# A post-norm transformer block with attention and a four-matrix FFN: one swish, one transpose, the last layer's lag, the last tile and the ramp's order moved

### What does this kernel compute?

```python
x = layernorm(x + attention(x, Wqkv, Wout))        # rotary q and k, softmax over a causal window of 128
h = silu((x @ w1.T) * s1) * ((x @ w2.T) * s2)      # 256 -> 1024, twice
h = gelu((h @ h1.T) * sh1)                         # 1024 -> 1024
h = gelu((h @ h2.T) * sh2)                         # 1024 -> 1024
x = layernorm(x + (h @ w3.T) * s3)                 # 1024 -> 256
```

### What was edited?

The tanh and swish of one GLU part (the fifth of a sequence) go from the end of their step to its head. The second turn of the normed rows goes ahead of a step's last FFN piece. In the ramp the transpose of the probabilities goes ahead of the weighing. The third layer runs three tiles behind instead of two, with four buffers for its operand instead of three; the output rows of each sequence move one tile later with it. The last tile of the last two products is made in two halves of 256 tokens, in a bank each, with two units of the third layer between the last tile's halves.

```diff
+MIDDLE = ("N",)
-SILU_STEP = {0: (0, 1), 1: (2, 3), 3: (4, 5), 4: (6, 7)}
+SILU_STEP = {0: (0, 1), 1: (2, 3), 3: (5,), 4: (6, 7)}
+SILU_EARLY = {3: (4,)}
-NH2 = 3
+NH2 = 4
+LAG_THIRD = 3
+HALVED = (TILES * PAIRS - QK - 1, TILES * PAIRS - 1)
...
 # TensorE, loop of steps
-                if LAG_WEIGH <= T < STEPS * NB + LAG_WEIGH:
+                b, f = divmod(T - FFN_AT, STEPS)
+                if LAG_WEIGH <= T < STEPS * NB + LAG_WEIGH and b >= 0:
                     weigh_behind(T - LAG_WEIGH)
                 if LAG_TURN <= T < STEPS * NB + LAG_TURN:
                     prob_transpose(T - LAG_TURN)
+                if LAG_WEIGH <= T and b < 0:
+                    weigh_behind(T - LAG_WEIGH)
                 for use in misc_uses(T, True):
                     misc(*use)
...
+                late = misc_uses(T, False)
+                for i in range(STEP_PIECES):
+                    if i == STEP_PIECES - 1 and 0 <= b < NB:
+                        for use in late:
+                            if use[0] in MIDDLE:
+                                misc(*use)
+                    if 0 <= b < NB:
+                        piece(b, STEP_PIECES * f + i)
+                for use in late:
+                    if not (0 <= b < NB and use[0] in MIDDLE):
+                        misc(*use)
...
 # TensorE, third layer and halved tile
                 for t in range(NT):
+                    if U == ROWS * PAIRS - 1 and t == 2:
+                        pe.wait_ge(h2_split, U + 2)
...
+            def halved_tile(G):
+
+                p, t = divmod(G, TILES)
+                o = t // QK
+                w = wc_hi_lo[G % NW]
+                pe.wait_ge(wc_in[G % NW], 16 * (G // NW + 1))
+                tile_free(p, o, QK - 1)
+                if o == 5:
+                    pe.wait_ge(y_sum, 2 * (NB - 2) + 1)
+                for half in range(2):
+                    tok = HALVES[half]
+                    for kk in range(QK):
+                        at = slice(kk * P, (kk + 1) * P)
+                        for n, (wt, a) in enumerate(passes(w[:, 0, at], w[:, 1, at],
+                                                           op_hi[(PRODUCTS * p + o) % NOP][:, kk, tok],
+                                                           op_lo[(PRODUCTS * p + o) % NOP][:, kk, tok])):
+                            mm = pe.matmul(ps_half[half][:, tok], wt, a, start=(o == 5 and kk == 0 and n == 0),
+                                           stop=(kk == QK - 1 and n == 2), skip_group_check=True)
+                    if o == 6 and half == 0:
+                        mm.then_inc(h2_mm, 1)
+                        third(ROWS * PAIRS - 4)
+                        third(ROWS * PAIRS - 3)
+                mm.then_inc(h2_mm, 1)
...
-                tile(G)
+                if G in HALVED:
+                    halved_tile(G)
+                else:
+                    tile(G)
                 if G == 2:
                     pe.wait_ge(w3_split, 1)
-                if G - 2 in units:
-                    third(units[G - 2])
-            for G in range(TILES * PAIRS - 2, TILES * PAIRS):
-                third(units[G])
+                if G - LAG_THIRD in units and G < TILES * PAIRS - 1:
+                    third(units[G - LAG_THIRD])
+            third(ROWS * PAIRS - 2)
+            third(ROWS * PAIRS - 1)
...
 # ScalarE, loop of steps: tanh of the fifth GLU part ahead of copy_scores
+                if b is not None:
+                    for m in SILU_EARLY.get(f, ()):
+                        gate_tanh(b, m)
                 if T < STEPS * NB and T % NT:
                     copy_scores(T)
...
 # VectorE, loop of steps: its swish ahead of merge
+                if b is not None:
+                    for m in SILU_EARLY.get(f, ()):
+                        swish(b, m)
                 if T < STEPS * NB:
                     merge(T)
...
 # VectorE, tiles: output rows one tile later (GpSimd and the stores likewise)
-                if t in (22, 23):
-                    out_rows(2 * p, t - 22)
+                if t in (23, 24):
+                    out_rows(2 * p, t - 23)
```

More of the change, by code:

```diff
@@ L317, in build @@
         y_s = sb("y_s", [P, NT, D])
-        assert cursor[0] <= zone_h0_end
+        assert cursor[0] <= zone_h0_end, (cursor[0], zone_h0_end)
         source = (r0, r1, r0, r4, r1, r2, r3)
@@ L328, in build @@
         ps_y = (banks[3:5], banks[5:7])
+        ps_half = (ps_tile[QK - 1], ps_y[0][0])
         N_CONST = 11
@@ L660, in _ @@
                     load_x1(2 * p)
-                if t == 26:
+                if t == 27:
                     results(2 * p)
                     load_x1(2 * p + 1)
-                if t == 6 and p > 0:
+                if t == 7 and p > 0:
                     results(2 * p - 1)
@@ L1104, in sum_gelu @@
                 m = u if u < KH else (QK + u - KH if u < KH + QK else u - KH - QK)
+                if U == ROWS * PAIRS - 1:
+                    for half in range(2):
+                        tok = HALVES[half]
+                        act.wait_ge(c_ready, 12 * PAIRS + half)
+                        act.activation(h2_s[U % NH2][:, tok], h2_s[U % NH2][:, tok], ACT.Gelu,
+                                       scale=sh2_s[:, m:m + 1]).then_inc(h2_ready, 1)
+                        act.wait_ge(h2_ready, U + 1 + half)
+                        act.wait_ge(w3_done, U - NH2 + 1)
+                        act.activation(h2_hi[U % NH2][:, tok], h2_s[U % NH2][:, tok], ACT.Copy).then_inc(h2_hi_ready, 1)
+                    return
                 act.wait_ge(c_ready, 12 * p + u - QK + 1)
@@ L1439, in tile_sum @@
                 dve.wait_ge(h2_mm, G + 1)
+                if G in HALVED:
+                    U = ROWS * p + t - 12
+                    dve.wait_ge(u3_ready, QK * p + m + 1)
+                    dve.wait_ge(h2_split, U - NH2 + 1)
+                    for half in range(2):
+                        tok = HALVES[half]
+                        if half == 1 and o == 6:
+                            dve.wait_ge(h2_mm, G + 2)
+                        op = dve.tensor_tensor(h2_s[U % NH2][:, tok], ps_half[half][:, tok],
+                                               (u3 if o == 5 else u2)[:, m, tok], ALU.add)
+                        if half == 1 or o == 6:
+                            op.then_inc(c_ready, 1)
+                        if half == 0 and o == 6:
+                            h2_bottom(U - 1)
+                            last_bottom(0)
+                    if o == 6:
+                        last_bottom(1)
+                    return
                 if o == 2:
@@ L1451, in tile_sum, with last_bottom @@
                                       ALU.add).then_inc(c_ready, 1)
+            def last_bottom(half):
+                U, tok = ROWS * PAIRS - 1, HALVES[half]
+                dve.wait_ge(h2_hi_ready, U + 1 + half)
+                dve.wait_ge(w3_done, U - NH2 + 1)
+                dve.tensor_tensor(h2_lo[U % NH2][:, tok], h2_s[U % NH2][:, tok], h2_hi[U % NH2][:, tok].bitcast(F32),
+                                  ALU.subtract).then_inc(h2_split, 1)
             def h2_bottom(U):
@@ L1462, in _ @@
                 p, t = divmod(G, TILES)
-                if G - 2 in units:
+                if G - 2 in units and G < TILES * PAIRS:
                     h2_bottom(units[G - 2])
@@ L1471, in _ @@
                     operand_bottom(K)
-                if t in (22, 23):
-                    out_rows(2 * p, t - 22)
[L1474 to L1479, removed]
+                if t in (23, 24):
+                    out_rows(2 * p, t - 23)
+                if t in (25, 26):
+                    normed(y_s, cmeanvar, t - 25, 2 * p, crstd_ready, y_ready)
+                if 0 < p < PAIRS and t in (3, 4):
+                    out_rows(2 * p - 1, t - 3)
+                if 0 < p < PAIRS and t in (5, 6):
+                    normed(y_s, cmeanvar, t - 5, 2 * p - 1, crstd_ready, y_ready)
             for pair in range(2):
@@ L1645, in _ @@
                     w_bottom(G + 5)
[L1646 to L1649, removed]
+                if t in (23, 24):
+                    inverse_deviation(2 * p, t - 23, cmeanvar, cmean_ready, crstd_step, crstd_ready)
+                if p > 0 and t in (3, 4):
+                    inverse_deviation(2 * p - 1, t - 3, cmeanvar, cmean_ready, crstd_step, crstd_ready)
             for pair in range(2):
```

### What does the profiler show before the change?

How to read it: one execution, slowest core, us unless ns; L and a number is a source line. 1 busy time by engine, 2 the same in 40 slices (tenths; PEclk the granted TensorE clock), 3 DMA queues, 4 the chain that set the end, 5 groups by cost and what they waited for, 6 DMA issues and landing times.

```text
span 1328.5 us, 21477 instructions
## 1 busy us (share of the span) xinstructions
PE 1254.5 (94%) x7116; PEld 988.9 (74%) x7116; DVE 805.8 (61%) x1495; ACT 647.4 (49%) x1855; POOL 535.9 (40%) x549
## 2 busy tenths in 40 slices
PE   5678989999999999999999999999999999999997
PEld 3446667777777777777777777788888888788886
DVE  4777745764764765675675672318767557557554
ACT  3664654644554554454464452247484274364332
POOL 2553664543452352353254471229644114104201
PEclk7768999999999999999999999999999999999999
DMA  5873599587579579578569977788795574574531
GB/s 140 253 207 80 180 283 317 175 253 251 190 215 297 171 201 314 175 202 298 189 193 303 326 248 246 278 302 306 267 388 177 192 265 162 184 276 159 160 109 48
DMA packets 111133, 298.31 MB, mean 225 GB/s; under 512 B 13552, under 2 KB 22384, under 8 KB 110896
## 3 DMA queue, kind: packets, MB, share of 16 engines
q1 hardware_dynamic: 110736, 296.55, 68.6%
q10 hardware_dynamic: 288, 0.39, 0.2%
HBM read 206.72 MB, written 81.00 MB: 217 GB/s over the span
## 4 chain that ended last, share of the span: by engine, by line
PE 76%; DVE 7%; issue 5%; POOL 4%; ACT 3%; DMA 3%; SPq 2%; DVEq 0%; ACTq 0%; POOLq 0%
PE bank L846 36%; PE bank L945 17%; PE bank L903 5%; PE bank L770 4%; PE bank L783 4%; PE bank L756 3%; PE bank L681 3%; PE bank L701 2%; DVE op_lo L1315 1%; PE bank L690 1%; POOL r L1576 1%; DMA ring_raw<-in_wffn 1%; DVE h_lo L1457 1%; ACT prob L995 1%; POOL r L1581 1%
## 5 line engine op out<-in xcount | busy, mean ns | idle before, releaser
L945 PE MATMUL bank<-op_hi,wc 128*128 128x512 f32 x896 | 286.8, 390 | 0.0
L1546 POOL TENSOR_TENSOR prob<-prob,inv 128x512 f32<-128x512 f32 x128 | 133.1, 1041 | 205.2 <-DVE inv L1243 205.2
L846 PE MATMUL bank<-h_hi,ring_hi 128*128 128x512 f32 x512 | 206.5, 403 | 5.2 <-POOL ring_lo L1519 4.7
L846 PE MATMUL bank<-h_hi,ring_lo 128*128 128x512 f32 x512 | 200.8, 392 | 0.0
L846 PE MATMUL bank<-h_lo,ring_hi 128*128 128x512 f32 x512 | 199.9, 390 | 0.0
L995 ACT ACTIVATE prob<-merged_s,low 128x128 f32<-128x128 f32 x512 | 198.3, 397 | 0.6 <-PE bank L770 0.5
L945 PEld LDWEIGHTS bank<-op_hi,wc 128*128 128x128 f32 x896 | 168.5, 188 | 33.9
L985 ACT ACTIVATE merged_s<-bank 128x256 f32<-128x256 f32 x192 | 63.1, 381 | 267.0 <-PE bank L756 266.7
L945 PE MATMUL bank<-op_lo,wc 128*128 128x512 f32 x448 | 175.0, 391 | 0.0
L1315 DVE TENSOR_TENSOR op_lo<-r,op_hi 128x512 fp32r<-128x512 f32 x112 | 97.0, 870 | 61.2 <-ACT op_hi L1074 60.9
L1219 DVE COPY_PREDICATED merged_s<-take_s,bank 128x256 f32<-128x256 uint8 x192 | 74.0, 439 | 95.8 <-ACT merged_s L985 94.6
(11 more groups left out here) (127 smaller groups left out, 2562.2 us busy)
## 6 DMA issues: line engine op xcount, KB each, us to landing
ring_hi<-w_hi_d SPq DMA_DIRECT2D x84, 512.0 KB, 5.4
ring_lo<-w_lo_d SPq DMA_DIRECT2D x84, 512.0 KB, 6.5
wc<-wc_d SPq DMA_DIRECT2D x84, 512.0 KB, 3.6
qk_s<-qk_d SPq DMA_DIRECT2D x124, 192.0 KB, 5.1
h_d<-h_s SPq DMA_DIRECT2D x64, 256.0 KB, 5.2
r<-h_d SPq DMA_DIRECT2D x64, 256.0 KB, 5.9
qk_d<-qk_hi SPq DMA_DIRECT2D x28, 512.0 KB, 6.6
wc_d<-wc SPq DMA_DIRECT2D x28, 512.0 KB, 6.1
```

The source lines that it names most:

```text
L846: mm = pe.matmul(acc[:, :], w, a, start=(first and n == 0), stop=(last and n == 2))
L945: mm = pe.matmul(ps_tile[m][:, :], wt, a, start=(o in OPENS and kk == 0 and n == 0), stop=(kk == QK - 1 and n == 2), skip_group_check=True)
L1546: pool.tensor_tensor(p[:], p[:], inv[T % 2][:].unsqueeze(2).broadcast_to([P, GH, P]), ALU.mult).then_inc(prob_ready, 1)
```

### How fast was the old version?

| what | before |
|---|---|
| time, median of 3 (range) | 1330.14 us (1329.58 to 1330.65) |
| profiled execution: its own time, its span | 1330.4 us, 1328.5 us |
| TensorE matmuls busy | 1254.5 us (94%) |
| VectorE, ScalarE, GpSimd busy | 805.8, 647.4, 535.9 us |
| TensorE busy in 0 to 130 us (the ramp) | 91.58 us, clock 0.74 |
| TensorE busy in 130 to 230 us | 93.26 us, clock 0.98 |
| TensorE busy in 230 to 785 us | 546.28 us, clock 1.00 |
| TensorE busy in 785 to 1330 us | 523.40 us, clock 0.99 |
| VectorE busy in 0 to 130 us | 90.58 us |
| the chain that ended last, by engine | TensorE 76%, VectorE 7%, issue 5%, GpSimd 4%, ScalarE 3%, DMA 3% |

### What did the forecast say?

TensorE was taken to bound the kernel, its matmuls busy 1254.5 of 1328.5 us. Terms 5 + 6 + 2.5 + 6 - 0.3 = 19.2 us, taken as 15 us, gave 1315 us, range 1308 to 1323 us.

### What happened to the run time?

Faster: a run takes 1.6% less time than it did.

| what | after |
|---|---|
| time, median of 4 (range) | 1308.84 us (1305.13 to 1310.84) |
| before, in the same session, median of 4 | 1330.39 us (1329.58 to 1330.96) |
| ratio, 95% interval | 0.9835 (0.9812 to 0.9858): by it 22.0 us less (18.9 to 25.0) |
| profiled execution: its own time, its span | 1305.13 us, 1303.3 us |
| TensorE matmuls busy | 1247.2 us (96%) |

The profiled execution of the changed kernel is the fastest of the four, 3.7 us under their median, so the two profiles differ by more (25.2 us of span) than the medians do. Over all sessions executions of the kernel before ran from 1326.8 to 1333.8 us.

A forecast was written before the change was run, and what follows sets the result against it.

The forecast's parts named there:

- 6 us for a third layer: Third layer one tile later: some 2.7 us more slack against waits of 7.8 us, longest 2.0; counted as 6 us.
- 2.5 for a turn: Turn ahead of the last piece: ScalarE and VectorE get a piece's time more for the split; 2.5 of 3.8 us.
- Five microseconds from the ramp: Ramp: transpose first takes 1.01 us out of a 3.66 us TensorE-VectorE loop; half of 10.7 us wait counted, 5 us.
- Six microseconds from the swish: Swish at its step's head: ready long before the piece that wants its bank; 6 of 7.8 us waited.
- The early swish could hold up the scores' merge and end near 1335 us: Slower case: probabilities 1.3 us late in eight sequences, full VectorE giving nothing back in the ramp; chance of slower 0.07.
- The halved tiles gain nothing and cost 0.3 us: Tail: last unit already starts almost as its split ends, about 0.2 us idle; 24 more, shorter matmuls cost about 0.3 us.
- 4 us taken off because some would return as waits one operation later: Whole kernel: some of the 19.2 us sum returns as waits one operation later, so 15 us was taken.

### Why was the prediction right, and which terms were off?

The forecast was 1315 us, with 1308 to 1323; the kernel took 1308.84 us, at the edge. At three of the four places the cause is the one named: TensorE's waits for the swish, for the split of the normed rows and for the third layer's operand went, and little came back. At the fourth, the ramp, the wait only changed its place. What the four parts gave alone adds up to the whole: 10.5 us (third layer a tile later) + 5.3 (early swish) + 4.9 (early turn) + 0.1 (ramp's order) = 20.8 us, against 22.0 us (18.9 to 25.0) measured for the change. The forecast's own sum, 19.2 us, was near that partly by luck: 5 us too many for the ramp stood against 7 too few for the third layer and the turn. The largest single part, and the main cause, is the third layer three tiles behind: alone it took the kernel to 1320.25 us, and the stretch from the first tile to the last matmul from 407.9 to 397.9 us.

- Each wait counted at what the trace lists, or less: too small. It counted 6 us for a third layer that waits 7.8 us, and 2.5 for a turn that is waited for 3.8 us; alone they gave 10.5 and 4.9. A listed wait begins where the matmul before it ends, but unhindered matmuls start 0.23 us apart while each lasts 0.39, and the first after a wait delays the next by another 0.11. At the swish the row says 0.98 us and the schedule loses 1.24. Seven waits of 7.8 us in all come to 9.6 us that way, and with the third layer's part alone the stretch of the tiles became 10.0 us shorter.
- Five microseconds from the ramp: wrong. The loop that it saw is real: with the transpose first, a step took 2.75 us where it had taken 3.66. But the ramp is not held by that loop alone. With its order alone the kernel took 1331.24 us, ratio 0.9999 (0.9985 to 1.0013). TensorE then waits 8.1 us for GpSimd's probabilities and 6.0 for VectorE's masks, where it had waited 2.1 and 10.7. The prediction left GpSimd out of the loop: GpSimd normalises the probabilities, in order behind splits of 2.4 to 2.6 us each. After two such steps the changed kernel is 2.6 us ahead, and at the next transpose, which waits for GpSimd's work behind the split of the weights (done at 71.4 us in the changed kernel, 71.5 before), 0.1 us. The next sequence's queries and keys arrive no sooner either: the scores that need them start at 90.0 us in the changed kernel and at 89.0 in the kernel before. No run moved GpSimd's splits or that load.
- Six microseconds from the swish: about right in size (5.3, from 3.2 to 7.6), by luck, as two errors cancel. In most steady sequences it wins 1.3 us, more than was counted. In the profile of the swish alone, a new wait for GpSimd's split of the weights in the first sequence (1.4 us), a longer wait for weight loads (1.7 us against 0.5) and a fall of TensorE's clock (1.5 us) gave back part. The first stands in the changed kernel too; since loads and the clock differ from one execution to the next, how much of the other two belongs to the swish stays open.
- The early swish could hold up the scores' merge and end near 1335 us: it does hold it up, and it costs nothing. In its step the masks start 1.24 us behind the transpose instead of 0.83, and no wait of TensorE on them appears in the loop. Nor did 1335 us follow from the forecast's own numbers: eight times 1.3 us lost, beside the 13.2 us that it counted for the other parts, is 1327 us, and VectorE, busy for 90.58 of the ramp's 130 us, is not full there.
- The halved tiles gain nothing and cost 0.3 us: right in kind. With whole tiles the same stretch took 397.9 us and with halves 398.6: they cost 0.7 us. With the third layer three tiles behind, three of its units stand between a whole last tile and the last unit, and no wait is left for the halves to cover.
- 4 us taken off because some would return as waits one operation later: outside the ramp one such wait shows, the 1.4 us for the split of the weights in the first sequence. This discount and the small prices made the forecast 6 us too slow, and the 5 us of the ramp, which never came, hid some of it.

### What carries over to other kernels?

Price a wait of a pipelined engine by the starts on both sides of it, not by the idle time that the profile lists: here 0.26 us more for each. A loop that ends in another engine's wait gives up its saving there; before counting a shorter loop, look for the next thing that the stretch must wait for, here a third engine that works through its own list in order, and a load. A tile more of distance between producer and consumer, paid with one more buffer, won more here than any single reordering inside a step (10.5 us against 5.3, 4.9 and 0.1).

### What did the runs show of the hardware?

TensorE's clock fell in the middle of the busy stretch of the tiles in three of the four profiles that still had the third layer's waits: those with the early swish, the early turn and the ramp's order alone, 0.1 to 1.6 us behind the end of the longest of these waits. Windows of the profile with the early swish alone (length, then busy us and number of instructions of TensorE, its weight loads, VectorE, ScalarE, GpSimd; then the granted clock, DMA share, GB/s):

```profile
1126.00:1129.00 3.00, 0.99 (x5) 0.53 (x4) 3.00 (x3) 1.84 (x4) 2.21 (x2) 0.99 1.07 317
1129.00:1131.00 2.00, 2.00 (x10) 2.00 (x11) 2.00 (x4) 0.00 (x0) 0.00 (x0) 0.50 0.63 231
1131.00:1133.00 2.00, 2.00 (x9) 1.72 (x8) 0.17 (x1) 0.00 (x0) 0.00 (x0) 0.67 0.00 0
1133.00:1135.00 2.00, 2.00 (x12) 1.68 (x11) 0.00 (x0) 0.17 (x1) 0.00 (x0) 1.00 0.00 0
```

After a wait of 2.01 us the clock was at 0.50, 1.2 GHz, and came back by 1133; matmuls of 256 columns started 0.21 us apart instead of 0.12. That stretch took 409.4 us against 407.9 in the kernel before, whose clock stayed at 1.00 after the same wait. The four profiles without these waits show no fall in the tiles. That the wait brings the fall about is not shown; if it does, taking a wait away can be worth more than its length.

Behind the third layer's waits stands a VectorE split that was slow beside GpSimd: in the kernel before, each of the seven (0.16 to 2.02 us) follows a split of 1.75 to 1.78 us. Timeline of the kernel before, the first unit of the third layer and a split with GpSimd idle:

```profile
929.30 1.73 POOL L1591 TENSOR_TENSOR wc<-wc_raw,wc 128x512 fp32r<-128x512 f32 x1
929.81 1.76 DVE L1457 TENSOR_TENSOR h_lo<-h_s,h_hi 128x512 fp32r<-128x512 f32 x1
...
931.63 0.38 PE L903 MATMUL bank<-w_hi,h_hi 128*128 128x256 f32 x1 [1.32 <-DVE h_lo L1457]
...
1136.48 0.68 DVE L1457 TENSOR_TENSOR h_lo<-h_s,h_hi 128x512 fp32r<-128x512 f32 x1
```

The same split takes 1.76 us beside GpSimd's operations of 128x512 and 0.68 us alone. No run kept GpSimd quiet there, so what the waits would then have been is not shown. The Trainium skill ("GPSIMD Engine Reference", Specifications) says that GpSimd shares its interfaces to SBUF with VectorE and contends with instructions that have two SBUF inputs, as this one has; the trace agrees, and gives the size, 2.6 times as long.
